# A four-stage graph network: one statically ordered block for eight graphs in place of ten barred turns

## The edit

All eight graphs stand in one block, unrolled, with no barrier between them. The order comes from a list scheduler at build time: each stage has the engines that it takes, a cost, the stages it needs, its PSUM turns and a due time; the stage that can start earliest goes next, and among those within 0.05 us of each other the one due first. A PSUM turn takes the bank that comes free first. `x` has two buffers; the 0/1 matrix for the convolutions is made from a second load of the adjacency instead of a copy of `ahead1`. The tail of attention goes tile by tile, as each tile's four heads are done. Exp writes over `masked`, which has three buffers. One VectorE operation makes the selection matrices of two node tiles at once. The bias of v is folded into that of the out-projection, and ELU takes two VectorE operations and one of ScalarE instead of three and one.

```diff
-        turn(0, None, None)
-        turn(1, 0, None)
-        with nc.Fori(0, BATCH - 2) as b:
-            turn(b + 2, b + 1, b)
-        turn(None, BATCH - 1, BATCH - 2)
-        turn(None, None, BATCH - 1)
+PERIOD, BEGIN, STEP, RECUR, LAYER = 255, 198.2, 2.55, 151, 25
+    def ordered(self):
...
+        while ready:
+            best = None
+            for stage in ready:
+                found = start_of(stage)
+                if found is not None:
+                    key = (round(found[0] / SLACK), jobs[stage][5], found[0])
+                    if best is None or key < best[0]:
+                        best = (key, stage, found)
...
+    for g in range(BATCH):
+        begin(g)
+        attend(g)
+        close(g)
+        recur(g)
+        choose(g)
+        convolve(g)
+    return plan.ordered()
...
+            add("dve", 0.45, ("recip", g, t), ("exp", g, HEADS * t + HEADS - 1), ("turn_recip", g, t - 2), due=due)
+            add("pe", 0.2, ("turn_recip", g, t), ("recip", g, t), ("weigh", g, t, 1), due=due)
+            add("dve", 0.3, ("keep", g, t), ("turn_recip", g, t), ("output", g, t - 2), due=due)
+            add("dve", 0.3, ("scale", g, t), ("keep", g, t), due=due)
+            add("pe", 0.4, ("output", g, t), ("scale", g, t), due=due)
+            add("dve", 0.75, ("y_add", g, t), ("output", g, t), due=due)
...
-                        nc.scalar.activation(prob[:, s % 2, :], masked[:, s % 2, :], ACT.Exp, scale=-1.0,
+                    nc.scalar.activation(masked[:, s % WINDOWS, :], masked[:, s % WINDOWS, :], ACT.Exp, scale=-1.0,
...
-                    nc.vector.tensor_scalar(onehot[:, i % 2, :], edgeT[:, i // FIXED, :],
-                                            slotnum[:, i % FIXED:i % FIXED + 1], None,
+                    nc.vector.tensor_scalar(onehot[:, i % HOTS, :, :], edgeT[:, t:t + 2, :], slotnum[:, k:k + 1], None,
                                             op0=ALU.is_equal).then_inc(onehot_ready, 1)
```

More of the change, by code:

```diff
@@ L38 @@
 F8_ONE = 0x38
-FIRST_SLOTS, STEP_SLOTS = 1, 37
-RINGS = {"a": 4, "b": 3}
[L44 to L83, removed]
@@ L86, in turns_of @@
[L86 to L112, removed]
@@ L115, in turn_table @@
[L115 to L121, removed]
+HOTS, WINDOWS = 2, 3
+PAIRS = TILES * FIXED // 2
+PERIOD, BEGIN, STEP, RECUR, LAYER = 255, 198.2, 2.55, 151, 25
+CHOOSE, SLOT, CONVOLVE, SLACK = 238, 3.75, -36, 0.05
+EDGE, EDGE1, RANK, TURN_EDGE = 60, 93.5, 62, 4.7
+RINGS = {"a": 4, "b": 3}
+LANES = ("sp", "pool", "act", "pe", "dve")
@@ new lines, with __init__, add, start_of @@
+HOP = 0.15
+class Plan:
+    def __init__(self):
+        self.jobs, self.last = {}, {}
+    def add(self, lanes, cost, stage, *after, turns=(), lag=0.0, due=0.0):
+        needs = set(after)
+        if stage[0] in self.last:
+            needs.add(self.last[stage[0]])
+        self.last[stage[0]] = stage
+        self.jobs[stage] = (lanes.split("+"), cost, lag, needs, turns, due)
+    def ordered(self):
+        jobs, ends, lane_free, order, table = self.jobs, {}, dict.fromkeys(LANES, 0.0), [], {}
+        banks = {ring: [[None, 0] for _ in range(n)] for ring, n in RINGS.items()}
+        users, missing = {}, {}
+        for stage, job in jobs.items():
+            needs = [need for need in job[3] if need in jobs]
+            job[3].intersection_update(needs)
+            missing[stage] = len(needs)
+            for need in needs:
+                users.setdefault(need, []).append(stage)
+        ready = [stage for stage in jobs if not missing[stage]]
+        def start_of(stage):
+            lanes, _, _, needs, turns, _ = jobs[stage]
+            begin = max([lane_free[lane] for lane in lanes] + [ends[need] + HOP for need in needs])
+            taken = []
+            for _, ring, _ in turns:
+                free = [(ends[last] + HOP if last else 0.0, k) for k, (last, _) in enumerate(banks[ring])
+                        if k not in taken and (last is None or last in ends)]
+                if not free:
+                    return None
+                when, k = min(free)
+                taken.append(k)
+                begin = max(begin, when)
+            return begin, taken
+        while ready:
[6 more added lines that the diff above has]
+                        best = (key, stage, found)
+            _, stage, (begin, taken) = best
+            lanes, cost, lag, _, turns, _ = jobs[stage]
+            for (name, ring, drain), k in zip(turns, taken):
+                table[name] = (ring, k, banks[ring][k][1], len(order))
+                banks[ring][k] = [drain, banks[ring][k][1] + 1]
+            for lane in lanes:
+                lane_free[lane] = begin + cost
+            ends[stage] = begin + cost + lag
+            order.append(stage)
+            ready.remove(stage)
+            for user in users.get(stage, ()):
+                missing[user] -= 1
+                if not missing[user]:
+                    ready.append(user)
+        assert len(order) == len(jobs)
+        return order, table
@@ L325, in _ @@
                                      start=True, stop=True).then_inc(wgate_made, 1)
+                pe.wait_ge(ident_set, 7)
+                nc.tensor.transpose(O[:, P:2 * P], rows[:, BV, :], ident[:, :]).then_inc(wgate_made, 1)
+                pe.wait_ge(wide_made, 1)
+                nc.tensor.matmul(O[:, 0:P], hxT[:, 0:P], wo[:, :], start=True, stop=True).then_inc(wgate_made, 1)
             @block.vector
@@ L350, in _ @@
                 in_parts(whh[:, :], whh2[:, 0, :], whh2[:, 1, :])
+                dve.wait_ge(wgate_made, LAYERS + 1)
+                nc.vector.tensor_copy(hxT[:, 0:P], O[:, P:2 * P]).then_inc(wide_made, 1)
+                dve.wait_ge(wgate_made, LAYERS + 2)
+                nc.vector.tensor_tensor(rows[:, BO, :], rows[:, BO, :], O[:, 0:P], op=ALU.add)
         nc.all_engine_barrier(sems_to_clear=range(sems[0].num, sems[-1].num + 1))
-        def stages(block, following, ahead, graph):
-            GRAPH_OF = {"a": ahead, "b": graph, "c": following}
-            ORDER = [stage for stage in order_of() if GRAPH_OF[stage[0][0]] is not None]
-            TURN = turn_table(ORDER)
+        with nc.Block() as block:
+            ORDER, TURN = plan_of()
+            PLACE = {stage: i for i, stage in enumerate(ORDER)}
@@ new lines, in bank_of, with wait_filled, wait_drained, full @@
+            def bank_of(turn):
+                ring, k, _, _ = TURN[turn]
+                return BANKS[ring][:, k, :]
+            def wait_filled(eng, turn):
+                ring, k, uses, _ = TURN[turn]
+                eng.wait_ge(filled[ring][k], uses + 1)
+                return bank_of(turn)
+            def wait_drained(eng, *turns):
+                for turn in turns:
+                    ring, k, uses, _ = TURN[turn]
+                    eng.wait_ge(drained[ring][k], uses + 1)
+            def full(turn):
+                return filled[TURN[turn][0]][TURN[turn][1]]
@@ L395, in _, with empty, uses_before, count @@
+            def empty(turn):
+                return drained[TURN[turn][0]][TURN[turn][1]]
+            def uses_before(stage, ring, k):
+                return sum(1 for r, bank, _, place in TURN.values() if r == ring and bank == k and place < PLACE[stage])
+            def count(g, per, i):
+                return g * per + i
             @block.sync
             def _(sp):
-                if ahead is not None:
-                    def load_tile(t):
-                        if t >= 2:
-                            sp.wait_ge(ahead1_ready, t - 1)
-                            sp.wait_ge(barred_ready, t - 1)
-                        sp.dma_start(raw[:, t % 2, :], A["adj"][bass.ds(ahead, 1), t * P:(t + 1) * P, :]
-                                     .rearrange("o p m -> p (o m)")).then_inc(raw_loaded[t % 2], 16)
-                    load_tile(0)
@@ L422, in _, with graph_of @@
[L422 to L433 removed]
+                def graph_of(array, g):
+                    return array[g:g + 1, :, :].rearrange("o (t p) c -> p (o t) c", p=P)
@@ new lines, in x_load, with store @@
+                def x_load(g):
+                    if g:
+                        wait_drained(sp, *(f"{g - 1}.nat{LAYERS - 1}_{j}" for j in range(HALVES)))
+                    sp.dma_start(ax[:, :, :], graph_of(A["x"], g)).then_inc(x_loaded, 16)
+                def store(g):
+                    wait_drained(sp, *(f"{g}.cnat{CONVS - 1}_{j}" for j in range(HALVES)))
+                    sp.dma_start(graph_of(out, g), hc[:, :, :]).then_inc(stored, 16)
+                does = {"h_load": h_load, "raw": raw_load, "raw1": raw1_load, "stack": stack_head, "x_load": x_load,
+                        "store": store}
@@ new lines, in count_all, with edge1_tile @@
+                def count_all(g):
+                    wait_drained(pool, f"{g}.counts")
+                    nc.gpsimd.partition_all_reduce(slots_all[:, :], slots_f[:, :], P,
```

(209 more changed lines are left out.)

1441 lines of the change are left out of this document (734 added, 707 removed).

## The program it belongs to

```python
def ln_relu(x): return maximum(_layernorm(x), 0.0)
# L0: 4 heads, softmax over the neighbours, then out-projection and layernorm
attn = where(adj[:, None] == 0, -1e9, einsum('bhnd,bhmd->bhnm', q, k) * scale)
x = x + layernorm(softmax(attn) @ v @ Wo.T + bo) * gamma + beta
# L1: three gated steps: aggr = A^T (h @ weight[i]); h = GRU(aggr, h)
# L2: of each node the first 25 neighbours, elementwise max of their features
agg = feats[first 25 neighbours].max(axis=2)
x = x + relu(concat([h, agg]) @ W + b)
# L3: twice: h = elu(h @ w_root + b + (A1^T h / deg) @ w_rel)
x = x + h
```

## Where the time went without the edit

| what | value |
| --- | --- |
| time, median of 3 (us) | 2334.64 (2324.81 to 2338.12) |
| the profiled execution (us) | 2331.03, span 2329.1 |
| TensorE matmul busy | 1806.8 us, 78%, 13430 instructions |
| VectorE busy | 1629.7 us, 70%, 3328 instructions |
| ScalarE busy | 1235.0 us, 53%, 2225 instructions |
| GpSimd busy | 349.2 us, 15%, 209 instructions |
| mean granted TensorE clock | 0.891 |

### Profiler output for the unedited kernel

One profiled execution on the slowest core, in us unless ns is written; L12 is line 12 of the kernel. 1 busy time (PEld: TensorE's weight loads), 2 busy tenths in 40 slices (PEclk: granted clock), 3 DMA queues, 4 the chain that ended last, 5 costly groups with the idle time before them and its releaser, 6 DMA issues. The chain is left out here.

```text
span 2329.1 us, 37310 instructions
## 1 busy us (share of the span) xinstructions
PE 1806.8 (78%) x13430; PEld 978.2 (42%) x13430; DVE 1629.7 (70%) x3328; ACT 1235.0 (53%) x2225; POOL 349.2 (15%) x209
## 2 busy tenths in 40 slices
PE   3747697878967789696985969878796978979665
PEld 2533454335533445344552435434453444534213
DVE  3535599557974589765994659966698659975683
ACT  2853676447743477445762547635675457734301
POOL 2300220003100031002300022000320014000000
PEclk7979799888988899897997979989898989989897
DMA  4100310012000120003100031000300021000000
GB/s 117 38 10 1 100 38 1 10 53 67 29 10 1 56 73 20 10 1 101 46 2 10 1 101 46 2 10 19 101 29 1 10 81 56 10 1 1 28 1 10
DMA packets 47513, 75.72 MB, mean 33 GB/s; under 512 B 3904, under 2 KB 29760, under 8 KB 46272
## 3 DMA queue, kind: packets, MB, share of 16 engines
q1 hardware_dynamic: 47296, 72.90, 10.7%
HBM read 43.52 MB, written 4.19 MB: 20 GB/s over the span
## 5 line engine op out<-in xcount | busy, mean ns | idle before, releaser
L1174 DVE TENSOR_TENSOR uT<-uT,G 128x512 f32<-128x512 f32 x768 | 489.7, 677 | 6.2 <-PE G L832 5.6
L831 PE MATMUL G<-onehot,high 128*128 128x512 f16 x776 | 320.5, 413 | 175.9 <-DVE onehot L1161 132.2
L520 ACT ACTIVATE prob<-masked,negmax 128x1024 f32<-128x1024 f32 x256 | 294.4, 1150 | 203.6 <-DVE negmax L1004 203.6
L1004 DVE CUSTOM_DVE_ANT_0 masked<-AB,edge 128x1024 f32<-128x1024 f32 x256 | 311.9, 1218 | 74.6 <-PE AB L700 74.6
L832 PE MATMUL G<-onehot,low 128*128 128x512 f16 x776 | 316.0, 407 | 0.0
L452 POOL TENSOR_SCALAR ahead<-raw 128x1024 uint8<-128x1024 int32 x64 | 236.6, 3696 | 412.8 <-DMA raw<-in_adj_dram 360.4
L713 PE MATMUL AB<-ident,prob 128*128 128x128 f32 x2048 | 272.7, 276 | 31.0 <-ACT probT L531 29.7
L531 ACT ACTIVATE probT<-AB 128x512 f32<-128x512 f32 x512 | 272.6, 582 | 2.6 <-PE AB L713 2.6
L713 PEld LDWEIGHTS AB<-ident,prob 128*128 128x128 f32 x2048 | 227.5, 141 | 109.3 <-ACT prob L520 61.2
L831 PEld LDWEIGHTS G<-onehot,high 128*128 128x128 f16 x776 | 77.2, 99 | 416.2 <-DVE onehot L1161 213.8
L1161 DVE TENSOR_SCALAR onehot<-edgeT,slotnum 128x1024 f16<-128x1024 f16 x384 | 198.0, 516 | 1.3 <-DVE attU L1026 0.2
(11 more groups left out here) (158 smaller groups left out, 2631.2 us busy)
## 6 DMA issues: line engine op xcount, KB each, us to landing
raw<-in_adj_dram SPq DMA_DIRECT2D x64, 512.0 KB, 3.5
stack<-probT SPq DMA_DIRECT2D x128, 128.0 KB, 2.4
edge<-ahead SPq DMA_DIRECT2D x8, 1024.0 KB, 6.8
ah<-in_x_dram SPq DMA_DIRECT2D x8, 512.0 KB, 4.0
ax<-in_x_dram SPq DMA_DIRECT2D x8, 512.0 KB, 8.2
out_dram<-h SPq DMA_DIRECT2D x8, 512.0 KB, 3.2
rows<-in_rows_dram SPq DMA_DIRECT2D x1, 320.0 KB, 4.0
wih<-in_wihT_dram SPq DMA_DIRECT2D x1, 192.0 KB, 2.6
```

The source lines that it names most:

```text
L520: nc.scalar.activation(prob[:, s % 2, :], masked[:, s % 2, :], ACT.Exp, scale=-1.0, bias=negmax[:, s:s + 1], accum_out=rowsum[:, s:s + 1])\
L831: nc.tensor.matmul(bank, high[:, t, :], hot[:, half], start=True, stop=False)
L1004: nc.vector.tensor_tensor_reduce(out=masked[:, s % 2, :], in0=S[:, :], in1=barred[:, s // HEADS, :], scale=-1.0, scalar=3.0e38, op0=ALU.ad ...
L1174: is_drained(nc.vector.tensor_tensor(uT[:, half], uT[:, half], wait_filled(dve, name), op=ALU.max), name)
```

## Timing with the edit

The edit saved 5.1% of the run time.

The changed kernel takes 2213.97 us (median of 4, 2212.59 to 2218.11) against 2336.38 us: ratio 0.9487, 95% interval 0.945 to 0.9523, so 122 us less. It is faster, inside the stated range of 2050 to 2225 us, and 84 us above the 2130 us named as likeliest.

What follows compares the result with a forecast made beforehand. No one engine was taken as the limit: in-order engines pass work in short steps, TensorE 86% busy. Head 225, seven periods of 252 (1764) and tail 147 gave about 2136, stated as 2130 us, range 2050 to 2225.

Steps and rivals of the forecast that it cites:

- the cause: Whole kernel: one block takes away barrier and restart and lets the next graph's projections run under the recurrence.
- the side: Whole kernel: faster by over 0.5% at chance 0.94, within 0.5% at 0.02, slower at 0.04.
- the head: Span up to the first counts matmul: 248.6 us before, forecast to fall to 225.
- 15.6 us of stillness at a boundary: Between two turns: nothing computes for 15.6 us around the counts matmul, put down to issue, not data.
- 252 us a period: From one graph's counts matmul to the next: 273.6 us before; 254 at 86% TensorE busy, 2 less from freer order.
- one boundary's 23 us: Before the first counts matmul: the saving of one turn boundary, 23 us, taken off the 248.6 us there.
- the tail takes 18 us less: Span from the last counts matmul to the end: 165 us less 18 is 147.
- its own sum: Whole kernel: 225, seven times 252 (1764) and 147 together make about 2136 us, stated as 2130.
- pairs and the shorter ELU: VectorE: onehot pairs and shorter ELU take off a few us; the tile-by-tile tail gives most back in small operations.
- the way to a loss: Tiles' tails: TensorE waits before small work while ready work waits, 3.5 us for 64 tiles, 224 us, time about 2355; slower 0.04.

## Afterwards

### Why the forecast had the cause and the side right, and the head wrong

The main cause of the 122 us is that work of two turns may now stand side by side in each engine's list. With every other part of the change kept, no barrier and no loop, and only the scheduler held to finish one old turn before the next, the kernel took 2367 us: 153 us slower than the change and 35 us slower than the kernel before. In the profile the stretch from the end of one recurrence to the next attention's first masking went from 43.0 us, with TensorE busy 22.6 us at a granted clock of 0.61, to 7.8 us with TensorE busy 7.2. The first such stretch, which holds neither a jump of the loop nor a convolution, took 33.1 us in the kernel before, 37.0 us with the turns held apart but no barrier, and 1.6 us after the change.

Part of what went was stillness at the boundaries. In the kernel before, TensorE stood 87.4 us in all ahead of the counts that open a turn (the bracket holds the idle time just before):

```profile
248.58 1.84 PE L816 MATMUL G<-ones,edgeT 128*128 128x1 f16 x64 [2.77 <-PEq L1316]
1358.87 0.37 PE L816 MATMUL G<-ones,edgeT 128*128 128x1 f16 x8 [8.76 <-issue]
1366.18 1.66 PE L816 MATMUL G<-ones,edgeT 128*128 128x1 f16 x56 [6.93 <-issue]
1897.29 1.86 PE L816 MATMUL G<-ones,edgeT 128*128 128x1 f16 x64 [5.08 <-PEq L1316]
```

The hardware loop of six turns jumps back five times, and at these five boundaries TensorE stood 13.5 to 15.7 us; at the three with the same barrier but no jump it was 2.8 to 5.1 us. The jumps would then hold some 53 us of stillness, an estimate from these eight boundaries. What that was worth in time is not shown, as no run kept the hand-written order and took only the barrier and the loop away; the turn-by-turn order had neither and was still slower than the kernel before.

- Forecast: no barrier and no restart win back 15.6 us of stillness at a boundary. That stillness is gone, but it was read too widely: in its second 7 us VectorE and GpSimd were already at work on the next normalisation (517.3 to 521.6 us), and boundaries without a jump have 5 us of it or less. A stop of all five engines, without clearing and without a loop, added to the turn-by-turn order cost 8 us over nine boundaries, so the stop was not the price by itself.
- Forecast: TensorE's work is about 218 us a graph at 86% busy, so 252 us a period. Measured 217.5 us of work, 85% busy, 255.5 us a period. The seven periods are 24 of the 84 us that the forecast was short.
- Forecast: the head loses one boundary's 23 us, so 225. This is the step that failed: it measured 268.7 us, 20 more than before, 44 of the 84 us. There was no such loss to win: at the boundary ahead of the first counts, where no jump stands, TensorE had waited 2.8 us. And the unrolled order puts the convolution's 0/1 matrix of the first graph, its loads, its GpSimd tiles and the sum of degrees over it, ahead of the first graph's own needs, since the scheduler lets whatever can start earliest go next. TensorE stood 7.1 us before that sum in the middle of attention, and the eighth masking came 17 us later than with this work moved behind the next graph's attention. With the move the head was 245.5 us, 3 us below that of before; with the turns held apart it was 246.2. The first masking, at 48.1 us before, came at 56.6 us after and at 55.5 us with the work moved.
- Forecast: the tail takes 18 us less, so 147. No reason was given, and no boundary lies behind the last counts. The tail measured 159.4 us, 6 less than before; that is 12 of the 84 us. The last 4 are the 6 us by which 2130 lay below its own sum, less 2 between the profiled execution and the median.
- Forecast: pairs and the shorter ELU save a few us of VectorE, and the tail by tiles takes most of it back. VectorE's total fell by 6 us, as said, but out of much larger sums, and that they nearly cancel is luck: the pairs save 46 us and the ELU 24, and the rows of the tail add up to 93 us more. The pairs undone alone cost 13 us.
- Forecast, as the way to a loss: TensorE stands before a tile's small work, 3.5 us for each tile. Something of this kind came, on another engine: VectorE stood 55.8 us in 14 waits before a tile's residual, whose root waited on GpSimd behind 3.7 us tiles of the 0/1 matrix or behind a reduction over partitions. With that GpSimd work moved, the wait fell to 3.2 us and the time to 2164 us. With the residuals and the next layernorm put off to the last tile instead, it took 2195 us; with both, 2157 us. So this half of the tail, tile by tile, is no part of the gain in this kernel: it lost 19 us, most of it to this wait. The other half, division and out-projection by tiles, was not tried alone.

What stays open: what the loop's jump was worth, how the 153 us of the turn-by-turn order divide between the hand-over and a convolution that this order left alone for 28 us at a turn's end, and how the 50 us of GpSimd's move divide between the tiles and the reduction, which were moved together.

### What to carry to other kernels

Where every engine still has gaps, let work of neighbouring iterations stand side by side in each engine's list before shortening any single operation: here that was worth 153 us against a turn-by-turn order, 46 us of saved VectorE work only 13. In a static order, look at the helper engines first: an operation of 0.2 us on the critical chain, placed behind a background tile on GpSimd, or a sum on TensorE that needs the last of these tiles, holds up the engines behind it. Price the head by itself; an order that starts whatever can start earliest brings work forward there that nobody needs yet.

### What the runs showed of the hardware

A reduction over partitions on GpSimd costs far more than its record. In the changed kernel (GpSimd's timeline):

```profile
381.67 0.56 POOL L700 TENSOR_TENSOR rstd_a<-rstd_a,minus_half 128x1 f32<-128x1 f32 x1
388.17 0.38 POOL L712 PARTITION_ALL_REDUCE maxdeg_all<-maxdeg  x1 [5.94 <-issue]
395.62 0.25 POOL L697 TENSOR_SCALAR rstd_y<-meanvar_y 128x1 f32<-128x1 f32 x1 [7.07 <-issue]
```

The reduction runs 0.38 us; 5.9 us stand before it and 7.1 us before the next ordinary operation, both with no record, in all 13 us between two roots of the tail. It is so at all 16 reductions of the changed kernel: 5.6 us or more before, 6.9 to 7.8 us behind, whatever operation comes next. The Trainium skill, GPSIMD Engine Reference, section 2.1 Instruction dispatch, says that the first call to a freshly loaded kernel pays about 6 us of instruction load that no profile shows. The 5.9 us ahead of the reduction agree with it in size, but they come at every reduction of this run. What fills the 7.1 us behind it the trace does not show.

A selection matrix of 1024 float16 elements a partition takes 498 to 526 ns on VectorE and one of 2048 takes 792 ns. The second 1024 elements cost 266 to 294 ns, so some 200 to 260 ns of each operation do not depend on its size: an estimate from the two lengths.
